# Decoder layer on one core: a quarter of the next batch's fp8 rounding moved from steps 1 to 6 of a group to its step 8

## The chip, the cores and the metric

One core of a Trainium2 chip runs the whole kernel in one launch. The metric is the device time of one execution in microseconds (us). The engines are named as in the profile: PE is TensorE's matmuls and PEld its weight loads, DVE is VectorE, ACT is ScalarE, POOL is GpSimd, SP is SyncE, which here only issues DMAs. PEclk is TensorE's granted clock, 1.00 being 2.4 GHz and 0.50 being 1.2 GHz.

## The reference, cut to what matters

The layer has a causal self attention, a second attention and a mixture of experts, each added to its input and followed by a layer norm. The change is in the second attention, whose projections take inputs rounded to fp8:

```python
def _div_clamp_fp8(x, scale):
    y = jnp.clip(x.astype(jnp.float32) / scale, -FP8_MAX, FP8_MAX)
    y = y.astype(jnp.bfloat16).astype(jnp.float32)
    return _fp8_roundtrip(y)
def _fp8_linear_pertensor(x, wq, w_scale, in_scale):
    xq = _div_clamp_fp8(x, in_scale)
    return jnp.einsum('bsi,oi->bso', xq * in_scale, wq) * w_scale
...
ln_out = _ln(hidden_states, ln_w, ln_b)          # (4, 512, 512)
q, k, v, qx = ...  # four of these linears of ln_out, each with its own in_scale
core = _gqa(q, k, v); xout = _gqa(qx, kx, vx)    # 8 groups of 2 heads, head size 128
catq = _div_clamp_fp8(concat(core, xout), proj_smooth)
return einsum(catq, wproj) * (proj_in_scale * proj_w_scale)
```

## The kernel before

The second attention runs 32 groups one after the other: 4 batches (b) times 8 groups of heads (g). Each group's loop has ten steps, `i` from 0 to 9. In each step every engine has its own list of work, written by hand, and the engines wait for each other on semaphores. An engine works its list strictly in order, so whatever stands ahead in the list delays all that stands behind.

Within one group `it` the engines compute the scores and outputs of this group and, beside them, prepare the next group `f = it + 1`:

- steps 0 to 8: PE makes scores (L871), DVE takes the row maxima (L1351), ACT the exponentials (L583), DVE divides (`normal`, L1377 and L1379), PE turns the tiles (L902), ACT copies them (L471), PE multiplies with the values (`attend`, L915). PE also projects the next group's queries, keys and values (L845), and DVE takes their statistics (`tile_stats`, `pair_scales`, L1301 to L1316) with one power on POOL in between (L387). DVE scales four output blocks of the group (`output`, L1372); the block called `output(0)` is scaled in step 8.
- after step 9: on DVE `last_normed` (L1324, four instructions, it normalises the last token block of the next group), `output(1)` (L1372), `fp8_bits` on the whole output of the group (L1159 to L1174), `opening` (L1358, L1360, L1351) and then four additions of the projected output (L1448). On PE `attend(5)`, `attend(6)`, `unit(f, 0)`, `attend(7)`, the other five units (L867, L864, transposes of the next group's normalised heads, which ACT reads out with L569), `opening` (the first scores of the next group, L871) and the output projection (16 matmuls, L996).
- PE's `unit(f, 0)` waits for two normalisations of the last blocks: ACT's (`normed`, L560, semaphore `z_u`) and DVE's `last_normed` (semaphore `z_d`).

The fp8 input `xq` of the *next batch* is made a quarter at a time by `quantised(b + 1, k)`, k = 0 to 3, in the groups g = 3 to 6 of batches 0 to 2, so in 12 of the 32 groups. It is a generator: four scalings (L1115), then the five operations of `fp8_bits` (L1159, L1162, L1165, L1169, L1174). `beside(i)` is called at the end of DVE's list of each step; there `next(spare, None)` runs the generator up to its next `yield`. So step 1 issues the four L1115, and steps 2 to 6 one operation each. Its input `lnT` comes from ACT a group earlier (`token_turned`, step 6); its output is first read by PE in group 7 of the batch, at step 0, and the semaphore `yq_ok` is also waited for by ACT's `token_turned` two quarters later. For batch 0 the four quarters are made before the first group, each as one run of the generator.

Of the kernel before, what the change touches and what calls it, by code (L numbers as in the profile page):

```python
# [81 lines left out]
def build(nc, a):  # L82
# [229 lines left out]
    with nc.Block() as block:  # L312
# [713 lines left out]
        def _(dve):  # L1026
# [54 lines left out]
            def token_stats(b, n):  # L1081
                if n == 0:
                    dve.wait_ge(s[f"x1_in{b % 3}"], (b // 3 + 1) * 16)
                else:
                    d.wait()
                norm_stats(xs[b % 3], s["var_x"])

            def token_normed(b, n):
                dve.wait_ge(s["rstd_x"], 2 * b + n + 1)
                dve.wait_ge(s["zT_ps"], b * K)  # L1090
                for j in range(J):
                    if n == 0:
                        d(normed(xs[b % 3], xs[b % 3], j))
                    else:
                        ins = normed(zln, xs[b % 3], j)
                if n == 1:
                    ins.then_inc(s["zln_ok"], 1)

            def row_stats(b):
                norm_stats(xs[b % 3], s["var_r"])  # L1100

            def row_normed(b):
                dve.wait_ge(s["rstd_r"], b + 1)
                for j in range(J):
                    ins = normed(xs[b % 3], xs[b % 3], j)
                ins.then_inc(s["zr2_ok"], 1)

            def quantised(b, k):

                dve.wait_ge(s["zT_ok"], b * K + k + 1)  # L1110
                dve.wait_ge(s["yq_ok"], b * K + k)
                if k == 0:
                    dve.wait_ge(s["kv_ps"], max(b - 1, 0) * G * NP)
                for q in range(4):
                    d(v.tensor_scalar(yq[:, q * S:(q + 1) * S], lnT[:, k % 2, :], inv_in[:, q, k:k + 1], FP8_MAX,  # L1115
                                      ALU.mult, ALU.min))
                yield 0
                d.wait()
                yield from fp8_bits(yq, eq, xq[:, b % 2, :, k, :], s["yq_ok"])

            def router_scores(b):
                dve.wait_ge(s["lg_ps"], b + 1)
                v.tensor_copy(lg.rearrange("p j e -> p (j e)"), bank[7][:, 0:J * E]).then_inc(s["lg_ok"], 1)
# [32 lines left out]
            def fp8_bits(y, e, out, done):  # L1156


                d(v.tensor_scalar(y, y, -FP8_MAX, None, ALU.max))  # L1159
                yield 1  # L1160
                d.wait()
                d(v.tensor_scalar(e.bitcast(U16), y.bitcast(U16), EXP_BITS, None, ALU.bitwise_and))  # L1162
                yield 2
                d.wait()
                d(v.tensor_scalar(e, e, FP8_TINY, FP8_MAGIC, ALU.max, ALU.mult))  # L1165
                yield 3
                d.wait()

                d(v.tensor_tensor(y, y, e, ALU.add))  # L1169
                yield 4  # L1170
                d.wait()
                if len(out.shape) == 3:
                    y, e = (m.rearrange("p (n c) -> p n c", n=4) for m in (y, e))
                v.tensor_tensor(out, y, e, ALU.subtract).then_inc(done, 1)  # L1174
# [153 lines left out]
            def context_stats(f):  # L1328
                dve.wait_ge(s["kvx_ps"], f + 1)
                d(v.bn_stats(stB[0:SC, 0, :], bank[7][0:SC, 0:GD]))  # L1330
                dve.wait_ge(s["vx_ok"], f)
                variances(CTX, 1, lambda: v.tensor_copy(svx, bank[7][0:SC, GD:2 * GD]).then_inc(s["svx_ok"], 1),
                          lambda: None)

            def context_values(f):

                dve.wait_ge(s["svx_ok"], f + 1)
                v.tensor_copy(vx, svx).then_inc(s["vx_ok"], 1)
# [25 lines left out]
            def group(it, front):  # L1364

                b, g = divmod(it, G)
                f = it + 1

                def output(n, done, count):

                    dve.wait_ge(done, count)
                    v.tensor_scalar(yb[:, n * S:(n + 1) * S], bank[7][:], inv_smooth[:, g * NY + n:g * NY + n + 1], FP8_MAX,  # L1372
                                    ALU.mult, ALU.min).then_inc(s["y_ok"], 1)

                def normal(m):
                    dve.wait_ge(s["pB_ok"], it * NS + m + 1)
                    d(v.reciprocal(mx[:, 3, m:m + 1], mx[:, 2, m:m + 1]))  # L1377
                    d.wait()
                    v.tensor_scalar(pB[:, m % 2, :], pB[:, m % 2, :], mx[:, 3, m:m + 1], None,  # L1379
                                    ALU.mult).then_inc(s["pn_ok"], 1)  # L1380

                rows_now, tokens_now = b > 0, b + 1 < B
                spare = iter(())
                if tokens_now and 3 <= g <= 6:
                    spare = quantised(b + 1, g - 3)
                if rows_now and g == 7:
                    spare = router(b - 1)

                def beside(i):
                    if rows_now and g == 0 and i == 1:  # L1390
                        row_stats(b - 1)
                    if rows_now and g == 0 and i == 3:
                        row_normed(b - 1)
                    if tokens_now and g == 0 and i == 5:
                        token_stats(b + 1, 0)
                    if tokens_now and g == 0 and i == 8:
                        token_normed(b + 1, 0)
                    if tokens_now and g == 1 and i == 1:
                        token_stats(b + 1, 1)
                    if tokens_now and g == 1 and i == 3:  # L1400
                        token_normed(b + 1, 1)
                    if rows_now and g == 6 and i == 2:
                        router_scores(b - 1)
                    if i > 0:
                        next(spare, None)

                for i in range(NS + 2):
                    if i == 0:
                        row_max(it, 1)
                        normal(0)  # L1410
                    if front and i == 0:
                        context_stats(f)
                    if 2 <= i < NS:
                        row_max(it, i)
                    if 2 <= i <= NS:
                        normal(i - 1)
                    if i == 0:
                        dve.wait_ge(s["xe_ok"], it + 1)
                        d(v.tensor_reduce(mx[:, 5, :], sxr, AX.X, ALU.add))
                        d.wait()  # L1420
                        d(v.reciprocal(mx[:, 6, :], mx[:, 5, :]))
                        d.wait()
                        v.tensor_tensor(sxr, sxr, mx[:, 6, :].unsqueeze(2).to_broadcast([P, NS, SC]),
                                        ALU.mult).then_inc(s["xn_ok"], 1)
                    if i in (3, 4):
                        output(i - 1, s["oB_ps"], it * 2 + (i - 2))
                    if i == 8:
                        output(0, s["oT_ps"], it * NS + J)
                    if front and i == 0:
                        context_normed(f)  # L1430
                    if front and i in (1, 2, 6, 7):
                        tile_stats(f, (1, 2, 6, 7).index(i))
                    if front and i in (3, 8):
                        pair_scales(f, (3, 8).index(i))
                    if front and i == 5:
                        context_values(f)
                    beside(i)
                if front:
                    last_normed(f)
                output(1, s["oT_ps"], (it + 1) * NS)  # L1440
                dve.wait_ge(s["y_ok"], (it + 1) * NY)
                dve.wait_ge(s["pr_ps"], it * J)
                list(fp8_bits(yb, eb, cat.rearrange("p n c -> p (n c)"), s["cat_ok"]))
                if front:
                    opening(f)
                for j in range(J):
                    dve.wait_ge(s["pr_ps"], it * J + j + 1)
                    v.scalar_tensor_tensor(out=xs[b % 3][:, j, :], in0=bank[j % 2][:], scalar=cproj[:, 0:1], in1=xs[b % 3][:, j, :],  # L1448
                                           op0=ALU.mult, op1=ALU.add).then_inc(s["pr_ok"], 1)
                dve.wait_ge(s["pr_ok"], (it + 1) * J)  # L1450
# [408 lines left out]
```

## Time and profile before

| | us |
|---|---|
| median of three runs | 2861.95 (2857.02 to 2875.63) |
| the profiled execution's own time | 2854.94 |
| its span, from the first to the last instruction | 2853.1 |
| mean granted TensorE clock in it | 0.86 |

The span begins with the self attention (until about 700 us), then the 32 groups of the second attention follow (about 794 to 2460 us), then the experts. All rows are from the one profiled execution, and times in them count from the start of its span.

### The profile page before, as it was taken

The page shows a single profiled execution, that of the slowest core. Times are in us where ns is not written, and L with a number is a line of the kernel's source. Part 1 is how long each engine was busy: PE and PEld are TensorE (multiplying, and loading weights), DVE is VectorE, ACT ScalarE, POOL GpSimd, SP SyncE. Part 2 cuts the span into 40 slices and gives each one's busy share as a digit, 9 for nine tenths or more (in the row PEclk, how much of TensorE's full clock was granted, in tenths as well). Part 3 has the DMA queues.
Part 4 walks back from the last instruction along what each step waited for, and adds up shares of the span by engine and source line. Part 5 has one row for each costly group of instructions (what it writes and reads, how often), then busy time and mean ns, then how long its engine had stood idle before and what let it go on. Part 6 is the DMA issues. An engine that isn't in the chain of part 4 may idle for free. (4 is left out here: it accounts for less than half of the span.)

```text
span 2853.1 us, 40851 instructions
## 1 busy us (share of the span) xinstructions
PE 2173.2 (76%) x15202; PEld 1363.1 (48%) x15210; DVE 1742.5 (61%) x4651; ACT 1009.3 (35%) x2059; POOL 504.7 (18%) x453
## 2 busy tenths in 40 slices
PE   3766767675489888888888888998898988546772
PEld 1332323232366656566666566666666665312220
DVE  6556464654576777686776785776766666451124
ACT  1333324232134434344444344344344343111112
POOL 3305050230011111010100110010010100024453
PEclk9676767767689999999998998999999999668886
DMA  4212020011111112121121231111121110479997
GB/s 118 63 45 67 1 74 23 15 45 56 66 45 45 60 45 67 62 89 60 45 57 48 63 112 38 45 47 58 47 91 58 46 44 8 156 276 297 323 272 226
DMA packets 62522, 242.77 MB, mean 85 GB/s; under 512 B 8512, under 2 KB 13248, under 8 KB 50944
## 3 DMA queue, kind: packets, MB, share of 16 engines
q1 hardware_dynamic: 31632, 158.77, 15.3%
q0 software_dynamic: 17824, 54.08, 8.6%
q10 hardware_dynamic: 12880, 27.41, 3.0%
q8 instruction: 120, 1.97, 0.3%
q14 instruction: 66, 0.54, 0.1%
HBM read 220.43 MB, written 42.88 MB: 92 GB/s over the span
## 5 line engine op out<-in xcount | busy, mean ns | idle before, releaser
L471 ACT ACTIVATE region<-ps 128x512 f32<-128x512 f32 (+3 forms) x408 | 238.5, 599 | 595.2 <-PE ps L902 336.2
L845 PE MATMUL ps<-heavy 128*128 128x256 f16 (+1 forms) x4096 | 372.4, 247 | 43.2 <-issue 22.3
L387 POOL TENSOR_TENSOR region<-region,mhalf 128x10 f32<-128x10 f32 (+1 forms) x96 | 147.1, 1532 | 1456.6 <-DVE region L1288 1456.6
L871 PE MATMUL ps<-region 128*128 128x512 f32 (+1 forms) x1024 | 366.3, 493 | 22.8 <-ACT region L569 21.2
L845 PEld LDWEIGHTS ps<-heavy 128*128 128x128 f16 x4096 | 319.2, 98 | 123.2 <-issue 52.7
L583 ACT ACTIVATE region<-ps,region 128x512 f32<-128x512 f32 x256 | 178.4, 697 | 275.3 <-DVE region L1351 274.7
L915 PEld LDWEIGHTS ps<-region 128*128 128x128 f32 x2048 | 248.6, 192 | 38.6 <-issue 30.4
L915 PE MATMUL ps<-region 128*128 128x128 f32 x2048 | 263.0, 277 | 0.4 <-DVE region L1372 0.3
L1351 DVE TENSOR_REDUCE region<-ps 128x1 f32<-128x512 f32 x256 | 175.5, 686 | 86.1 <-PE ps L871 86.1
L664 PE MATMUL ps<-region 32*128 32x384 f16 (+3 forms) x1536 | 140.4, 389 | 105.8 <-DVE region L1204 75.5
L560 ACT ACTIVATE region<-ps,region 128x128 f32<-128x128 f32 x512 | 189.6, 471 | 83.1 <-DVE region L1316 83.1
L871 PEld LDWEIGHTS ps<-region 128*128 128x128 f32 x1024 | 175.4, 234 | 56.6 <-ACT region L569 30.2
L1224 DVE SCALAR_TENSOR_TENSOR region<-region 128x768 f32<-128x768 f32 (+1 forms) x96 | 144.2, 1502 | 94.6 <-ACT region L508 94.6
L902 PE MATMUL ps<-ident,region 128*128 128x128 f32 x1024 | 157.8, 277 | 57.3 <-DVE region L1379 54.2
L1204 DVE TENSOR_REDUCE region<-ps 128x2 f32<-128x1024 f32 (+3 forms) x128 | 101.6, 820 | 144.8 <-PE ps L712 144.8
L996 PE MATMUL ps<-heavy,region 128*128 128x512 f16 x512 | 153.2, 458 | 20.9 <-DVE x L1448 8.0
L902 PEld LDWEIGHTS ps<-ident,region 128*128 128x128 f32 x1024 | 114.3, 141 | 100.9 <-DVE region L1379 88.2
L569 ACT ACTIVATE region<-ps,hln 128x512 f32<-128x512 f32 x192 | 130.5, 712 | 71.6 <-PE ps L867 69.0
L1372 DVE TENSOR_SCALAR region<-ps,inv_smooth 128x512 bf16<-128x512 f32 x128 | 95.8, 748 | 91.2 <-PE ps L915 81.9
L504 ACT ACTIVATE region<-ps 128x768 f32<-128x768 f32 (+1 forms) x96 | 84.7, 882 | 188.3 <-PE ps L706 170.4
L867 PE MATMUL ps<-ident,region 128*128 128x128 f32 x640 | 98.1, 285 | 66.8 <-ACT region L569 41.2
L664 PEld LDWEIGHTS ps<-region 32*128 32x128 f16 x1536 | 59.9, 113 | 154.1 <-issue 107.6
(241 smaller groups left out, 3315.8 us busy)
## 6 DMA issues: line engine op xcount, KB each, us to landing
heavy<-wbd SPq DMA_DIRECT2D x32, 1536.0 KB, 6.3
heavy<-in_w1v1T SPq DMA_DIRECT2D x32, 1536.0 KB, 10.1
heavy<-in_wprojT POOLq DMA_DIRECT2D x32, 512.0 KB, 4.9
region<-in_wkvxT SPq DMA_DIRECT2D x32, 512.0 KB, 3.6
region<-in_w2a ACTq DMA_DIRECT2D x29, 512.0 KB, 5.1
wbd<-heavy POOLq DMA_DIRECT2D x8, 1536.0 KB, 5.4
region<-in_w2b ACTq DMA_DIRECT2D x29, 256.0 KB, 6.1
heavy<-in_wbT POOLq DMA_DIRECT2D x8, 768.0 KB, 6.8
```

What stands on the lines that cost most here:

```text
L387: nc.gpsimd.tensor_tensor(out, in_, mhalf[0:out.shape[0], 0:n], ALU.pow).then_inc(done, 1)
L471: nc.scalar.activation(out, in_, ACT.Copy, scale=scale).then_inc(done, 1)
L560: ins = nc.scalar.activation(zu[:, j, u, :], src, ACT.Identity, scale=rB[:, j // 2, c:c + 1], bias=nB[:, j // 2, c:c + 1])
L583: nc.scalar.activation(pB[:, i % 2, :], bank[5 + i % 2][:], ACT.Exp, bias=mx[:, 1, i:i + 1], accum_out=mx[:, 2, i:i + 1]).then_inc(s["pB_o ...
L664: mm(out, halves[rows, g, part1, blk1], halves[rows, g, part2, blk2], start=first, stop=False, skip_group_check=True)
L845: last = mm(out, xq[:, f // G % 2, q, k, blk], wb[:, f % 2, part, k, c:c + w], start=(n == 0), stop=(n == 7))
L871: return mm(out, uf[:, q, blk], uf[:, k, 0:w], start=True, stop=True)
L902: last = nc.tensor.transpose(bank[3 + i % 2][:, t * P:(t + 1) * P], pB[:, i % 2, t * P:(t + 1) * P], ident[:])
L915: last = mm(bank[7][:, blk], vB[:, it % 2, t, :], pt[:, t, blk], start=(t == 0), stop=(t == J - 1))
L996: last = mm(bank[j % 2][:], cat[:, n, j * P:(j + 1) * P], wproj[:, it % 2, n * D:(n + 1) * D], start=(n == 0), stop=(n == NY - 1))
L1224: v.scalar_tensor_tensor(out=p, in0=p, scalar=EXP_RATIO, in1=e2[:, m % 2, :].rearrange("p (h s) -> p h s", h=2)[:, :, 0:w], op0=ALU.mult, ...
L1351: v.tensor_reduce(mx[:, 1, i:i + 1], bank[5 + i % 2][:], AX.X, ALU.max, negate=True).then_inc(s["max_ok"], 1)
```

## The change

The generator is no longer spread over the steps. In groups 3 to 6 its whole run, nine DVE instructions, is issued at the end of DVE's list of step 8, after `normal(7)`, `output(0)` and `pair_scales(f, 1)`, and ahead of `last_normed(f)`. The instructions, their operands and their semaphores are the same, and no other engine's list changes.

```diff
@@ -1381,8 +1381,6 @@
                 rows_now, tokens_now = b > 0, b + 1 < B
                 spare = iter(())
-                if tokens_now and 3 <= g <= 6:
-                    spare = quantised(b + 1, g - 3)
                 if rows_now and g == 7:
                     spare = router(b - 1)
@@ -1401,6 +1399,8 @@
                     if rows_now and g == 6 and i == 2:
                         router_scores(b - 1)
+                    if tokens_now and 3 <= g <= 6 and i == 8:
+                        list(quantised(b + 1, g - 3))
                     if i > 0:
                         next(spare, None)
```

## Rows read from the trace of the kernel before

**Rows 1.** The page's first part: busy time of each engine

```profile
PE 2173.2 (76%) x15202; PEld 1363.1 (48%) x15210; DVE 1742.5 (61%) x4651; ACT 1009.3 (35%) x2059; POOL 504.7 (18%) x453
```

**Rows 2.** Windows, groups 3-6, batches 0-2: length, busy PE, PEld, DVE, ACT, POOL, PEclk

```profile
954.10:1157.50 203.40, 175.22 (x1275) 126.14 (x1273) 156.41 (x454) 89.06 (x199) 21.63 (x16) 1.00 0.18 53
1362.20:1577.90 215.70, 192.53 (x1318) 138.16 (x1317) 157.04 (x455) 90.54 (x202) 21.26 (x16) 0.94 0.17 50
1788.30:2007.90 219.60, 197.48 (x1318) 140.89 (x1317) 157.14 (x454) 90.53 (x202) 21.25 (x16) 0.91 0.17 49
```

**Rows 3.** Timeline, DVE, groups 2 and 3 of batch 1 (start, length, instruction)

```profile
1311.44 0.67 DVE L1419 TENSOR_REDUCE region<-region 128x8 f32<-128x512 f32 x1
...
1340.68 0.75 DVE L1372 TENSOR_SCALAR region<-ps,inv_smooth 128x512 bf16<-128x512 f32 x1
...
1362.19 0.67 DVE L1419 TENSOR_REDUCE region<-region 128x8 f32<-128x512 f32 x1
...
1391.62 0.74 DVE L1372 TENSOR_SCALAR region<-ps,inv_smooth 128x512 bf16<-128x512 f32 x1
...
1413.14 0.67 DVE L1419 TENSOR_REDUCE region<-region 128x8 f32<-128x512 f32 x1
```

**Rows 4.** Timeline, DVE, the last quarter of batch 0 in one run

```profile
739.92 1.67 DVE L1115 TENSOR_SCALAR heavy<-heavy,inv_in 128x512 bf16<-128x512 f32 x4
...
746.21 0.28 DVE L1330 BATCH_NORM_STATS2 region<-ps 64x6 f32<-64x128 f32 x1
```

**Rows 5.** Timeline, all engines, end of group 5 of batch 0

```profile
1086.26 2.94 PE L915 MATMUL ps<-region 128*128 128x128 f32 x24
...
1087.35 1.37 DVE L1324 TENSOR_SCALAR region<-ps,region 128x128 f32<-128x128 f32 x4
1087.46 2.20 ACT L560 ACTIVATE region<-ps,region 128x128 f32<-128x128 f32 x6 [0.57 <-DVE region L1316]
...
1089.72 0.66 PE L867 MATMUL ps<-ident,region 128*128 128x128 f32 x4 [0.52 <-ACT region L560]
1090.21 1.06 PE L915 MATMUL ps<-region 128*128 128x128 f32 x8
...
1095.63 2.86 PE L871 MATMUL ps<-region 128*128 128x512 f32 x18 [0.67 <-ACT region L569]
...
1098.52 0.69 DVE L1358 TENSOR_REDUCE region<-ps 128x8 f32<-128x512 f32 x1 [1.76 <-PE ps L871]
...
1102.33 1.61 DVE L1448 SCALAR_TENSOR_TENSOR x<-ps,cproj,x 128x512 f32<-128x512 f32 x2 [0.47 <-PE ps L996]
```

**Rows 6.** Timeline, PE and DVE, ends of groups 4 and 6 of batch 1

```profile
1452.74 5.38 PE L871 MATMUL ps<-region 128*128 128x512 f32 x18 [0.67 <-ACT region L569]
...
1458.15 0.69 DVE L1358 TENSOR_REDUCE region<-ps 128x8 f32<-128x512 f32 x1 [4.29 <-PE ps L871]
...
1463.01 1.61 DVE L1448 SCALAR_TENSOR_TENSOR heavy<-ps,cproj,heavy 128x512 f32<-128x512 f32 x2 [0.69 <-PE ps L996]
...
1467.66 0.67 DVE L1419 TENSOR_REDUCE region<-region 128x8 f32<-128x512 f32 x1
...
1569.06 0.69 DVE L1358 TENSOR_REDUCE region<-ps 128x8 f32<-128x512 f32 x1 [3.64 <-PE ps L871]
```

**Rows 7.** Timeline, PE, before the first group

```profile
773.59 3.92 PE L867 MATMUL ps<-ident,region 128*128 128x128 f32 x16 [6.91 <-ACT region L560]
...
780.37 5.38 PE L871 MATMUL ps<-region 128*128 128x512 f32 x18 [0.57 <-ACT region L569]
```

**Rows 8.** Windows: PEclk before the first group and at two group ends

```profile
760.00:766.00 6.00, 6.00 (x55) 4.95 (x54) 1.78 (x8) 1.41 (x5) 0.00 (x0) 0.76 0.01 3
...
773.00:793.00 20.00, 16.35 (x50) 10.30 (x51) 3.23 (x6) 6.84 (x13) 0.00 (x0) 0.50 0.00 0
1090.00:1104.00 14.00, 10.99 (x66) 6.92 (x65) 10.08 (x13) 5.45 (x9) 0.00 (x0) 1.00 0.00 1
...
1452.30:1462.60 10.30, 9.86 (x30) 5.81 (x31) 4.93 (x7) 2.06 (x5) 0.00 (x0) 0.50 0.00 0
```

## Prediction, made before the changed kernel had run

> **What bounds the kernel now.** I began with the page's engine totals: PE is busy 76% of the span and DVE 61% [rows 1]. No engine is saturated, so the order of the waits decides, and it has to be read where the change acts. These are the 12 groups 3 to 6 of batches 0 to 2. The windows over them give 203.4, 215.7 and 219.6 us, together 638.7 [rows 2], or 50.9, 53.9 and 54.9 us a group for the same work. What differs is the granted clock: 1.00, 0.94 and 0.91. DVE is busy 156 to 157 of these us, PE 175 to 197.
>
> The reader should then compare two neighbouring groups of batch 1. Group 2 turns tokens as group 3 does, but rounds nothing. From the first row of a group (L1419, step 0) to `output(0)` in step 8 it takes 1340.68 - 1311.44 = 29.24 us; group 3, with the nine instructions spread over steps 1 to 6, takes 1391.62 - 1362.19 = 29.43 [rows 3]. So some 6.3 us of DVE work cost the path 0.2 us there. DVE has that much slack in steps 1 to 6, and PE and the other waits set the pace.
>
> The end of a group is another stage. The timeline of batch 0, group 5 [rows 5] reads: PE ends `attend(4)` to `attend(6)` at 1086.26 + 2.94 = 1089.20 and then stands still. DVE's `last_normed` ends at 1087.35 + 1.37 = 1088.72, ACT's last normalisation (L560) at 1089.66, and 0.06 us later `unit(f, 0)` starts (L867, 1089.72). From there everything hangs together: `attend(7)` stands behind `unit(f, 0)` on PE, `output(1)` waits for `attend(7)`, then come the other units, each through ACT, the opening (to 1098.49) and the output projection. Nothing in this chain has slack for a late `unit(f, 0)`; DVE's `last_normed` itself has 1089.66 - 1088.72 = 0.94 us.
>
> **Part 1: what steps 1 to 6 gain.** The trace bounds it by 0 (if the PE wait beside it stays) and, by the pair above, 0.2 us. I take 0.2: 12 x 0.2 = 2.4 us. The nine instructions hold no DMA, and the changed list moves past none. The block's own waits (`lnT` written a group earlier, `yq_ok`, the projections of the batch before) are met long before step 8, and its readers are step 0 of group 7 or later, so nobody waits for its result.
>
> **Part 2: what step 8 pays.** The same nine instructions in one run are in the trace: the last quarter of batch 0 starts at 739.92 and the next, independent instruction at 746.21 [rows 4], so 6.3 us. Behind them on DVE are `last_normed`, `output(1)`, `fp8_bits`, the opening and the additions; `pair_scales`, which ACT needs, stands ahead and is not delayed. `last_normed` ends at 1088.72 + 6.3 = 1095.0 on this group's clock, `unit(f, 0)` starts at 1095.1 instead of 1089.72: 5.4 us later. Only the 0.94 us of slack hide part of the block (without that cover it would be 6.3). 12 x 5.4 = 64.8 us.
>
> **Part 3: the clock.** PE then stands still from 1089.20 to 1095.1, 5.9 us. The trace has an idle time of nearly that length ahead of the same instructions: 6.91 us before the units of the first group [rows 7]. From 773 to 793 the granted clock is 0.50 [rows 8]: sixteen L867 took 3.92 us (four of them 0.66 at full clock, [rows 5]) and the opening 5.38 (2.86). At the end of an ordinary group the clock stays at 1.00 in one case (1090 to 1104) and falls to 0.50 in another (1452.3 to 1462.6) [rows 8]; batch 1's group 3 at full clock lasts 1413.14 - 1362.19 = 50.95 us, its group 4 with the fall 1467.66 - 1413.14 = 54.52 [rows 3, 6]. So one fall at the opening costs 3.6 us, and some groups of before pay that already. With 5.9 us of idle every one of the 12 should fall, and earlier, ahead of the units.
>
> The price of a fall has two ends. Lower: 3.6, the fall as the trace has it. Upper: half clock from the first unit to the projection. The first group took 780.37 + 5.38 - 773.59 = 12.2 us from the first unit to the end of the opening [rows 7]; with eight matmuls of `attend(7)`, 1.06 us at full clock and so 2.1 at half, it is 14.3, against 1098.49 - 1089.72 = 8.8 at full clock [rows 5]: 5.5. From the opening's end seen by DVE (L1358) to the last addition (L1448) the half clock took 1464.62 - 1458.15 = 6.5 us against 1103.94 - 1098.52 = 5.4 [rows 5, 6]: 1.1 more, 6.6 in all. I take 5.4. The clock came back amid dense projections after another long wait (0.76 from 760 to 766 [rows 8]); `unit(f, 0)`, `attend(7)` and three units follow each other densely too and may bring it back, whereupon the sparse last units let it fall again at the opening as in the slow groups. The dense part at half clock costs about 1.8 (estimated within 0 and the 2.2 by which its 2.2 us at full clock grow), the second fall 3.6.
>
> The Trainium skill ("TensorE: Matmul & The Clock Gate", section "HAM oscillation — how this bites in real kernels") prices such a fall as the throttled time x (1 - 1.2/2.4), so half of it. For the 10.3 us of the slow group that would be 5.1 us, where the group's length shows 3.6, as part of the stretch is waiting that no clock shortens. By the page the five groups at full clock would pay 1.5 us more each and the result would be 7.5 us higher; the sum here goes by the measured 3.6.
>
> The falls already paid come off. Five of the 12 groups run at full clock (all four of batch 0, whose window shows 1.00, and batch 1's group 3): 5 x 5.4 = 27.0. Five have the fall of 3.6 (groups 4 and 5 of batch 1, 3 to 5 of batch 2): 5 x 1.8 = 9.0. The two groups 6 of batches 1 and 2 have a shorter one: DVE's wait for the opening is 3.64 us there, between 1.76 at full clock and 4.29 with the fall [rows 5, 6], so I count (3.64 - 1.76)/(4.29 - 1.76) x 3.6, about 2.6: 2 x 2.8 = 5.6. Together 41.6 us.
>
> **Sum.** 64.8 - 2.4 + 41.6 = 104.0 us. The profiled execution took 2854.94, so 2958.9. The median of the runs is 7.0 us above it. I read that as two falls more somewhere in the 32 groups; in 12 of them the fall is now fixed, so I add 20/32 of it, 4.4: **2963 us**.
>
> **The rivals.**
> 1. *The fall costs only 3.6 in all:* the clock falls during the idle time and is back for most of the units. Then part 3 is 5 x 3.6 + 2 x 1.0 = 20.0 and the time 2941.7. For it: ACT's copies pace the units anyway. Against: rows 7, where the units ran long.
> 2. *The half clock holds throughout,* 6.6 a group: 5 x 6.6 + 5 x 3.0 + 2 x 4.0 = 56.0, time 2977.7. For it: rows 7, where it held for 20 us.
> 3. *The longer wait puts the fall where it is free,* and units and opening run at full clock. Then the 12 groups save the falls paid now, 5 x 3.6 + 2 x 2.6 = 23.2: 2854.9 + 64.8 - 2.4 - 23.2 = 2894. Against: the units at 0.50 in rows 7 and 8.
> 4. *Faster:* steps 1 to 6 are bound by DVE once the nine instructions are out of the way of the row maxima and divisions, which ACT and PE wait for in every step. This decides if more than 5.4 us a group come back there; all 6.3 would give 12 x (6.3 - 5.4) = 11 us, so 2844. Against: 0.2 us between groups 2 and 3.
> 5. *No difference:* PE reaches `unit(f, 0)` late for another reason, and the block hides there: 2862. Against: PE is idle 0.52 us just ahead of `unit(f, 0)`, not late.
>
> **How the numbers follow.** Forecast 0.53, rival 1 0.20, rival 2 0.15, rival 3 0.07, rival 4 0.02, rival 5 0.03. A run can shift by some falls in the 20 other groups (the runs of before are 19 us apart), so the range goes from rival 1 less 17 to rival 2 plus 12, 2925 to 2990, and leaves out rivals 3 to 5 and a little more. About 1% is what a measurement of this kernel can tell from no change: slower 0.95 (the forecast and rivals 1 to 3, rival 3 being 1.1% over the median), same 0.03, faster 0.02.
>
> **What the changed profile would show.** Steps 1 to 6 of the 12 groups: from L1419 to `output(0)` 0.2 us less, not several. The nine instructions in one row of some 6.3 us between L1316 and L1324. PE idle for 5.5 to 6.5 us ahead of `unit(f, 0)`, released by DVE L1324, not ACT L560. PEclk 0.50 in units and opening of all 12 groups, the opening at about 5.4 us. Groups of some 61 us. The forecast fails if the idle time is much under 5 us, if the clock stays at 1.00 (rival 3), or if the steps ahead shrink by microseconds (rival 4).

## The result and the profile after

The changed kernel takes 2947.71 us (median of four runs, 2934.18 to 2956.64) against 2859.48 for the kernel before: a ratio of 1.0294, 95% interval 1.0261 to 1.0328. It is slower, as forecast, and by 88 us where 2963 us (104 us over the profiled execution, and 4.4 for the median) was predicted. The median of before is of four runs here, one more than above. The profiled execution took 2947.79 us, 92.9 more than that of before.

The windows over the 12 changed groups (length, busy PE, PEld, DVE, ACT, POOL, then PEclk) answer to [rows 2]:

```profile
954.40:1192.90 238.50, 194.36 (x1275) 140.24 (x1273) 159.84 (x454) 89.30 (x199) 20.13 (x16) 0.89 0.15 45
1396.70:1639.90 243.20, 199.44 (x1319) 145.32 (x1317) 160.03 (x455) 90.66 (x202) 20.12 (x16) 0.89 0.15 44
1850.10:2097.20 247.10, 204.78 (x1318) 148.49 (x1317) 160.03 (x454) 90.70 (x202) 20.13 (x16) 0.87 0.15 43
```

Together 728.8 us against 638.7, so 90 of the 92.9 us are there; the other 3 lie outside these groups. DVE is busy for the same 160 us a batch; the clock is down to 0.87 to 0.89, where it was 1.00, 0.94 and 0.91. Of batch 1's groups 2 and 3, which answer to [rows 3], DVE's timeline has (start, length, instruction):

```profile
1345.97 0.67 DVE L1419 TENSOR_REDUCE region<-region 128x8 f32<-128x512 f32 x1
...
1375.22 0.74 DVE L1372 TENSOR_SCALAR region<-ps,inv_smooth 128x512 bf16<-128x512 f32 x1
...
1396.73 0.67 DVE L1419 TENSOR_REDUCE region<-region 128x8 f32<-128x512 f32 x1
...
1425.97 0.74 DVE L1372 TENSOR_SCALAR region<-ps,inv_smooth 128x512 bf16<-128x512 f32 x1
```

Both groups now need 29.24 us up to `output(0)`: the rounding that left steps 1 to 6 gave back 0.19 us. The end of a group is another picture. This is group 3 of batch 2, all engines, for [rows 5]:

```profile
1880.13 2.94 PE L915 MATMUL ps<-region 128*128 128x128 f32 x24
...
1881.13 0.17 DVE L1316 SCALAR_TENSOR_TENSOR region<-region 128x10 f32<-128x10 f32 x1
1881.24 1.68 DVE L1115 TENSOR_SCALAR heavy<-heavy,inv_in 128x512 bf16<-128x512 f32 x4
1881.34 2.21 ACT L560 ACTIVATE region<-ps,region 128x128 f32<-128x128 f32 x6 [0.58 <-DVE region L1316]
...
1886.40 1.22 DVE L1174 TENSOR_TENSOR heavy<-heavy 128x2048 f16<-128x2048 bf16 x1
1887.54 1.36 DVE L1324 TENSOR_SCALAR region<-ps,region 128x128 f32<-128x128 f32 x4
```

PE ends its matmuls at 1883.07, ACT its normalisation at 1883.55; DVE works on the block for 6.3 us (1881.24 to the start of L1324 at 1887.54), and `last_normed` ends at 1888.90. PE alone, from there on, with its idle time in brackets:

```profile
1889.00 1.09 PE L867 MATMUL ps<-ident,region 128*128 128x128 f32 x4 [5.93 <-issue]
1889.88 1.92 PE L915 MATMUL ps<-region 128*128 128x128 f32 x8
1891.59 1.70 PE L867 MATMUL ps<-ident,region 128*128 128x128 f32 x8
1893.52 0.65 PE L867 MATMUL ps<-ident,region 128*128 128x128 f32 x4 [0.23 <-ACT region L569]
1895.04 0.66 PE L867 MATMUL ps<-ident,region 128*128 128x128 f32 x4 [0.87 <-ACT region L569]
1895.63 0.27 PE L864 MATMUL ps<-ident,region 64*128 64x64 f32 x1
1896.57 5.38 PE L871 MATMUL ps<-region 128*128 128x512 f32 x18 [0.67 <-ACT region L569]
```

`unit(f, 0)` starts 0.10 us behind `last_normed` (the profile puts the wait down to "issue"; the time of L1324 shows whom it waited for), after 5.93 us of idle where before it was 0.52. The first units run at half clock (four L867 in 1.09 us, not 0.66), those from 1893.52 on at full clock, the opening again at half clock. The windows say the same (PEclk is the third number from the end):

```profile
1885.50:1892.00 6.50, 3.00 (x14) 3.03 (x15) 3.53 (x7) 0.78 (x1) 0.00 (x0) 0.55 0.01 3
1892.50:1895.50 3.00, 1.90 (x13) 1.39 (x11) 2.86 (x5) 2.22 (x3) 0.00 (x0) 0.93 0.00 0
1896.00:1905.50 9.50, 8.93 (x27) 5.50 (x28) 3.99 (x7) 2.19 (x5) 0.00 (x0) 0.52 0.00 0
```

But not every group falls twice. In group 4 of batch 0 the first units are slow and the opening is not:

```profile
1053.47 1.08 PE L867 MATMUL ps<-ident,region 128*128 128x128 f32 x4 [5.89 <-issue]
...
1060.87 2.86 PE L871 MATMUL ps<-region 128*128 128x512 f32 x18 [0.67 <-ACT region L569]
```

To tell waiting from clock, each group is cut at the start of `unit(f, 0)`. The part ahead of it (from L1419) shows what is late, the part behind it (to the next L1419) what the clock does; the latter is 17.25 us at full clock. The cut holds for these two kernels because PE works ahead of `unit(f, 0)` at full clock in both: its busy time there is 364.2 us before and 363.7 us after, and the clock's fall lies in the wait. For the 12 groups, in order, in us:

| | ahead, mean | behind |
|---|---|---|
| before | 34.07 | 17.3 17.3 17.3 17.3, 17.3 20.8 20.9 19.5, 21.0 21.0 20.9 19.5 (mean 19.16) |
| after | 39.23 | 21.6 18.8 22.5 21.2, 18.8 22.4 22.5 21.2, 22.6 22.6 22.6 21.2 (mean 21.50) |

In sums, 470.8 - 408.8 = 62.0 us are lateness of `unit(f, 0)` (5.17 a group), and 258.0 - 229.9 = 28.1 us lie behind it (2.34 a group). The other 19 groups with a `unit(f, 0)` are together 1 us shorter.

### The profile page after: what moved, and what is told of

Same layout as the page of the kernel before. It is cut to its first block and busy times, and to the rows that moved or that the text cites. A ratio compares the mean times of both kernels' runs of the same rounds, so it can differ in the third digit from the quotient of the medians.

```text
span 2946.0 us, 40859 instructions
## 1 busy us (share of the span) xinstructions
PE 2206.4 (75%) x15210; PEld 1391.0 (47%) x15210; DVE 1751.4 (59%) x4651; ACT 1010.7 (34%) x2059; POOL 501.0 (17%) x453
## 5 line engine op out<-in xcount | busy, mean ns | idle before, releaser
L845 PE MATMUL ps<-heavy 128*128 128x256 f16 (+1 forms) x4096 | 372.4, 247 | 45.2 <-ACT region L560 22.9
L871 PE MATMUL ps<-region 128*128 128x512 f32 (+1 forms) x1024 | 372.1, 501 | 22.8 <-ACT region L569 21.2
L915 PEld LDWEIGHTS ps<-region 128*128 128x128 f32 x2048 | 258.9, 198 | 38.6 <-issue 30.4
L915 PE MATMUL ps<-region 128*128 128x128 f32 x2048 | 273.3, 283 | 0.4 <-DVE region L1372 0.3
L867 PE MATMUL ps<-ident,region 128*128 128x128 f32 x640 | 111.5, 313 | 129.0 <-issue 70.8
L871 PEld LDWEIGHTS ps<-region 128*128 128x128 f32 x1024 | 180.0, 240 | 57.8 <-ACT region L569 30.8
L902 PE MATMUL ps<-ident,region 128*128 128x128 f32 x1024 | 157.9, 277 | 53.0 <-DVE region L1379 49.6
L996 PE MATMUL ps<-heavy,region 128*128 128x512 f16 x512 | 156.4, 466 | 18.4 <-DVE region L1174 5.6
L902 PEld LDWEIGHTS ps<-ident,region 128*128 128x128 f32 x1024 | 114.3, 141 | 96.2 <-DVE region L1379 83.5
L867 PEld LDWEIGHTS ps<-ident,region 128*128 128x128 f32 x640 | 83.1, 161 | 151.0 <-issue 79.8
```

Of the source, the lines that this page charges most:

```text
L845: last = mm(out, xq[:, f // G % 2, q, k, blk], wb[:, f % 2, part, k, c:c + w], start=(n == 0), stop=(n == 7))
L867: last = nc.tensor.transpose(bank[n % 2][:, j * P:(j + 1) * P], zu[:, j, n, :], ident[:])
L871: return mm(out, uf[:, q, blk], uf[:, k, 0:w], start=True, stop=True)
L902: last = nc.tensor.transpose(bank[3 + i % 2][:, t * P:(t + 1) * P], pB[:, i % 2, t * P:(t + 1) * P], ident[:])
L915: last = mm(bank[7][:, blk], vB[:, it % 2, t, :], pt[:, t, blk], start=(t == 0), stop=(t == J - 1))
L996: last = mm(bank[j % 2][:], cat[:, n, j * P:(j + 1) * P], wproj[:, it % 2, n * D:(n + 1) * D], start=(n == 0), stop=(n == NY - 1))
```

## The experiments

The theory: the block costs because it stands ahead of `last_normed`, which has 0.94 us of slack (lateness), and because PE's wait lets the clock fall (price behind `unit(f, 0)`). The rivals: a run of nine dependent instructions costs its time in any place; the clock has no part, or is the larger part.

**Where the block stands.** The same block, first behind `last_normed`, then at step 1:

```diff
-                    if tokens_now and 3 <= g <= 6 and i == 8:
-                        list(quantised(b + 1, g - 3))
...
                 if front:
                     last_normed(f)
+                if tokens_now and 3 <= g <= 6:
+                    list(quantised(b + 1, g - 3))
```

> The nine instructions as one block, but behind last_normed and ahead of output(1). Theory (the price is the late unit(f, 0), and the clock that falls in PE's wait for it): unit(f, 0) starts as early as before, PE's wait ahead of it is 0.5 us again, and the block has to pass through output(1) and the output's rounding instead. DVE waits there 2.6 us for attend(7) and 1.8 us for the opening at full clock, so of 6.3 us about 2 us show in each of the 12 groups at full clock and none where the opening runs at half clock: 2860 to 2890 us. Rival (nine dependent instructions in one run cost their 6.3 us or more wherever they stand): no better than the changed kernel, about 2948 us.

Measured: 2869.95 us, ratio to the kernel before 1.0006 (0.998 to 1.0033). In group 4 of batch 0:

```profile
1039.72 1.66 DVE L1115 TENSOR_SCALAR heavy<-heavy,inv_in 128x512 bf16<-128x512 f32 x4
1040.81 0.66 PE L867 MATMUL ps<-ident,region 128*128 128x128 f32 x4 [0.51 <-ACT region L560]
...
1052.13 0.69 DVE L1358 TENSOR_REDUCE region<-ps 128x8 f32<-128x512 f32 x1 [0.68 <-PE ps L871]
```

PE waits 0.51 us again, and behind the block DVE still waits 0.68 us for the opening, here at half clock (4.29 in [rows 6]). The medians are 3.8 us apart, which is within the runs' spread; the 12 groups of the profiled execution take 647.1 us, 8 more than before. So `last_normed` ahead of the block saves nearly the whole loss. But the place is not free. In seven groups the opening is at half clock, as in seven of before, and the part behind is no longer than in those (19.5 to 21.0 us). In the other five, as in group 3 of batch 0, the opening is at full clock; there DVE's rounding of the output is late, PE waits 1.98 us ahead of the projection (L996), the clock falls, and the part behind takes 19.9 to 20.0 us, 2.6 to 2.8 more than with the full clock throughout (about 2 were expected):

```profile
993.50 2.86 PE L871 MATMUL ps<-region 128*128 128x512 f32 x18 [0.67 <-ACT region L569]
998.34 5.33 PE L996 MATMUL ps<-heavy,region 128*128 128x512 f16 x16 [1.98 <-issue]
```

```profile
999.00:1002.00 3.00, 3.00 (x9) 1.06 (x8) 2.04 (x4) 1.38 (x3) 0.00 (x0) 0.51 0.00 0
```

The block is cheap here in part because so many groups pay for a fall anyway. Then the block at step 1:

```diff
-                    if tokens_now and 3 <= g <= 6 and i == 8:
+                    if tokens_now and 3 <= g <= 6 and i == 1:
```

> The nine instructions as one block at the end of step 1. Theory: last_normed is not late by the block, PE's wait ahead of unit(f, 0) stays 0.5 us, but the row maxima and divisions of steps 2 and 3 come some 5 us late, PE waits for them, and DVE's later waits (about 2 us in step 6, under 1 us elsewhere) give a part back: 3 to 5 us a group, 2890 to 2920 us. Rival (a block costs the same in any step): unit(f, 0) 5 us late as well and the clock falls in PE's wait, about 2948 us.

Measured: 2910.74 us, 1.0147 (1.0092 to 1.0201). `unit(f, 0)` is 4.3 us late in the mean of the 12, but PE's wait just ahead of it is 0.52 us as before: the lateness is made in the steps. In group 4 of batch 0 DVE's next row maximum waits out the block, and PE waits for what follows from it:

```profile
1012.09 1.65 DVE L1115 TENSOR_SCALAR heavy<-heavy,inv_in 128x512 bf16<-128x512 f32 x4
...
1017.22 1.23 DVE L1174 TENSOR_TENSOR heavy<-heavy 128x2048 f16<-128x2048 bf16 x1
...
1018.36 0.68 DVE L1351 TENSOR_REDUCE region<-ps 128x1 f32<-128x512 f32 x1
```

```profile
1020.96 0.63 PE L902 MATMUL ps<-ident,region 128*128 128x128 f32 x4 [2.54 <-ACT region L471]
```

PE has such a wait, 2.44 to 2.54 us, in all 12 groups. In group 4 of batch 0 and group 4 of batch 2 the clock stays at 1.00 up to `unit(f, 0)`, which comes 2.4 to 2.5 us late. In the other ten the clock falls behind the wait, and `unit(f, 0)` comes 3.7 to 7.5 us late. Group 3 of batch 1 is one of them (two L871 took 1.02 us at full clock):

```profile
1402.16 0.73 PE L807 MATMUL ps<-ident,x 128*128 128x128 f32 x4 [2.45 <-ACT region L471]
...
1403.55 1.91 PE L871 MATMUL ps<-region 128*128 128x512 f32 x2
```

The windows from L1419 to `unit(f, 0)` of group 4 of batch 0 and of groups 3 and 6 of batch 1 show the lateness with the clock:

```profile
1009.23:1045.35 36.12, 29.85 (x237) 22.35 (x236) 27.33 (x93) 16.23 (x39) 5.03 (x4) 1.00 0.24 72
1390.53:1428.34 37.81, 31.89 (x241) 23.59 (x240) 27.31 (x93) 16.80 (x40) 5.04 (x4) 0.95 0.24 70
1555.52:1598.68 43.16, 37.76 (x265) 27.82 (x263) 27.48 (x94) 15.56 (x38) 5.03 (x4) 0.88 0.21 62
```

So the 52 us lost ahead of `unit(f, 0)` are not waiting alone. With 2.45 us in every group, as in the two at full clock, they would be some 29 (an estimate from those two); the other 23 would be the clock's. Behind `unit(f, 0)` the mean is 18.75 us, not 21.50. The block costs half of what it costs in the changed kernel, again as a wait and a fall of the clock behind it, at another place.

**How much slack there is.** Only the last two instructions at step 8:

```diff
+                    if tokens_now and 3 <= g <= 6:
+                        if 1 <= i <= 4:
+                            next(spare, None)
+                        if i == 8:
+                            list(spare)
+                    elif i > 0:
-                    if i > 0:
                         next(spare, None)
```

> Only the last two of the nine instructions (2.5 us) at step 8, the others spread over steps 1 to 4. Theory (last_normed has 0.95 us of slack, beyond it unit(f, 0) is late by what is added): unit(f, 0) 1.3 to 1.5 us later than before, PE's wait ahead of it 2.0 us, 12 x 1.4 = 17 us, with falls of the clock as often as before or somewhat more: 2870 to 2900 us. Rival (the slack is as large as DVE's wait for attend(7), 2.6 us): nothing is late, 2860 us.

Measured: 2892.86 us, 1.0104 (1.0048 to 1.016). Group 4 of batch 0:

```profile
1041.80 2.94 PE L915 MATMUL ps<-region 128*128 128x128 f32 x24
1046.74 0.63 PE L867 MATMUL ps<-ident,region 128*128 128x128 f32 x4 [1.99 <-issue]
```

2.5 us of work make `unit(f, 0)` 1.49 us late, so 1.0 us is hidden: the slack that [rows 5] show, and not the 2.6 us of the rival. The part behind is 20.15 us in the mean of the 12, 1.0 above before. Behind the wait of 2.0 us none of the 12 stays at full clock (18.9 to 22.3 us), where before five did.

**What the spread rounding cost.** It is left out for batches 1 to 3, which use batch 0's inputs:

```diff
-                            last = mm(out, xq[:, f // G % 2, q, k, blk], wb[:, f % 2, part, k, c:c + w],
+                            last = mm(out, xq[:, 0, q, k, blk], wb[:, f % 2, part, k, c:c + w],
...
-                if tokens_now and 3 <= g <= 6:
-                    spare = quantised(b + 1, g - 3)
...
+                    if tokens_now and 3 <= g <= 6 and i == 6:
+                        v.memset(carrier[:], 0.0).then_inc(s["yq_ok"], 1)
```

> Leaves out the rounding of batches 1 to 3 (their projections take batch 0's inputs); one instruction of 0.06 us gives the semaphore. Theory (spread over steps 1 to 6 the nine instructions cost 0 to 0.4 us a group): groups 3 to 6 shorter by 0.2 to 0.4 us up to unit(f, 0), 2 to 5 us in all plus or minus the falls of the clock: 2845 to 2865 us. Rival (steps 1 to 6 are bound by DVE): several us a group, 2800 us or less.

Measured: 2849.62 us, 0.9935 (0.9908 to 0.9962). `unit(f, 0)` comes 0.21 us earlier than before, 2.6 us in all; this is what the whole rounding cost the path in its old place. The rest of the 16 us between the medians is not lateness: in the profiled executions the part behind is 18.68 us against 19.16, so 5.7 us in the 12. Those two executions as a whole are only 3.2 us apart, and where the rest of the 16 us lies stays open.

**The clock by itself.** PE is kept busy in its waits, with matmuls of a constant into a PSUM bank that is free there. First 46 in the wait ahead of `unit(f, 0)`, in the 12 groups of the changed kernel:

```diff
+            def spin(n):
+                for _ in range(n):
+                    mm(bank[6][:, 0:P], ident[:], ident[:], start=True, stop=True)
...
                 attend(6)
+                if b + 1 < B and 3 <= g <= 6:
+                    spin(46)
```

> The changed kernel, with 46 matmuls of a constant into a free PSUM bank between attend(6) and unit(f, 0) in the 12 groups, so that PE is busy for about 4.9 of the 5.9 us in which it waits; nothing else is changed. Theory (the late unit(f, 0) costs 5.0 us a group, the first fall of the clock 1.5 us, a second fall at the opening 2.5 to 3.7 more): unit(f, 0) starts when it does in the changed kernel, units at full clock, the fall at the opening as often as in the kernel before: 2905 to 2935 us. Rival (the clock has no part in it, the loss is all waiting): 2948 us as the changed kernel.

Measured: 2968.04 us, 1.0344 (1.0303 to 1.0384). The expectation missed, as the filling was twice as long as I had taken it to be: 92 records, 10.44 us, and `unit(f, 0)` another 4.2 us late.

```profile
986.80 10.44 PE L872 MATMUL ps<-ident 128*128 128x128 f32 x92
997.07 0.60 PE L867 MATMUL ps<-ident,region 128*128 128x128 f32 x4
```

Still the first units are at full clock, and the part behind is 18.70 us. With 22 instead of 46:

> The changed kernel with 22 matmuls of a constant in PE's wait ahead of unit(f, 0) in the 12 groups; in the run with 46 each took about 0.22 us and they made unit(f, 0) another 4 us late, 22 take 4.9 of the 5.9 us. Theory (late unit(f, 0), a first fall of the clock in PE's wait, a second at the opening): unit(f, 0) as late as in the changed kernel, no first fall, so groups of the 12 without a fall have 17.3 us behind unit(f, 0) and not 18.8, those with a fall at the opening 19.5 to 21 and not 21 to 22.6: 12 x 1.5 us off the changed kernel, more where the opening then stays at full clock, 2905 to 2932 us. Rival (all is waiting, the clock has no part): 2948 us.

Measured: 2919.09 us, 1.0205 (1.0177 to 1.0233). PE's timeline, group 4 of batch 0:

```profile
1045.15 5.08 PE L872 MATMUL ps<-ident 128*128 128x128 f32 x44
1051.20 0.63 PE L867 MATMUL ps<-ident,region 128*128 128x128 f32 x4 [0.98 <-issue]
...
1057.08 2.86 PE L875 MATMUL ps<-region 128*128 128x512 f32 x18 [0.67 <-ACT region L569]
```

The part ahead is 39.23 us, as in the changed kernel, so nothing of the lateness is gone; the part behind is 17.2 us in six groups and 18.9 to 21.0 in six. The mean went from 21.50 to 18.79: the fall in PE's wait costs 1.5 us directly (18.75 against 17.25 where nothing else falls), and the opening falls in six of the 12 groups, not in ten. By the two ratios, 1.0294 and 1.0205, that is some 25 us of the changed kernel's 88; in the 12 groups of the profiled executions it is 32.5.

The falls at the opening are laid to the last units, where PE waits 0.4 to 0.9 us at a time for ACT's copies; the kernel before pays for them too. To test that, these waits are filled in the kernel before, in every group:

```diff
                     for n in range(1, NU + 1):
+                        spin({3: 4, 4: 8}.get(n, 0))
                         unit(f, n)
+                    spin(6)
                     opening(f)
```

> The kernel before, with 4, 8 and 6 such matmuls ahead of the fourth and fifth unit and the opening of every group, where PE waits for ACT's copies; nothing else is changed. Theory (the falls at the opening come from the sparse units, and 19 of 31 groups pay 0.6 to 3.8 us for one, 50 us together): no fall at the opening in any group, every group's part behind unit(f, 0) 17.3 to 17.6 us, about 2810 us. Rival (the clock falls whatever PE does there, or the extra matmuls delay the units by as much): 2855 to 2880 us.

Measured: 2852.31 us, 0.9957 (0.9936 to 0.9978). No fall in any group, but the filling was too long again: 18.8 us behind `unit(f, 0)` in every group. The changed kernel with both of these fillings, the 46 ahead of `unit(f, 0)` as well, was expected at about 2870 us and took 2963.42, 1.0328 (1.0289 to 1.0366), as both were too long: `unit(f, 0)` came 4.2 us later than in the changed kernel, and the part behind it took 18.74 us in the mean. With half of the filling in the kernel before, `spin({3: 2, 4: 4}.get(n, 0))` and `spin(3)`:

> The kernel before with 2, 4 and 3 such matmuls ahead of the fourth and fifth unit and the opening of every group, which is what PE's waits there hold. In the run with 4, 8 and 6 the clock stayed at full in all groups, but every group's part behind unit(f, 0) took 18.8 us. Theory: 17.3 to 17.5 us in every group with no fall, against a mean of 18.9 before, so about 45 to 50 us less, 2810 to 2820 us. Rival (half as many no longer hold the clock): some groups at 19.5 to 21 us, 2835 to 2860 us.

Measured: 2811.32 us, 0.9815 (0.9792 to 0.9839): the fastest version, 136 us below the changed kernel. The windows of all groups, first this kernel, then the changed one:

```profile
794.40:2413.00 1618.60, 1453.53 (x10625) 1069.45 (x10625) 1180.31 (x3560) 701.62 (x1576) 170.26 (x133) 1.00 0.19 57
```

```profile
794.40:2512.00 1717.60, 1465.47 (x9943) 1054.10 (x9940) 1165.94 (x3497) 691.85 (x1550) 166.06 (x133) 0.93 0.18 53
```

The clock is 1.00 in the mean of 1600 us, and all 12 groups have 17.25 or 17.26 us behind `unit(f, 0)`. Group by group against the kernel before, the parts behind `unit(f, 0)` are 51.7 us shorter in sum, in 17 of the 31 groups by 2.3 to 3.8 us: these are the falls that before paid, and as much as the 52 us between the medians (the two profiled executions as a whole are 43.8 us apart). Last, the changed kernel with both, 22 ahead of `unit(f, 0)` and 2, 4 and 3 behind it:

> The changed kernel with both: 22 matmuls in the wait ahead of unit(f, 0) in the 12 groups, and 2, 4 and 3 behind it in every group. Theory: no fall in any group, so the difference to the kernel before with its units filled is the late unit(f, 0) alone, 12 x 5.2 = 62 us: 2872 to 2882 us. Rival (the clock is the larger part of the change's loss): a difference of less than 40 us.

Measured: 2869.02 us, 1.0015 (0.9998 to 1.0031). Group 4 of batch 2 now ends like this on PE, with no idle time among the units and the opening at full clock:

```profile
1897.32 0.63 PE L867 MATMUL ps<-ident,region 128*128 128x128 f32 x4 [0.98 <-issue]
...
1901.67 0.66 PE L867 MATMUL ps<-ident,region 128*128 128x128 f32 x4
...
1902.46 0.94 PE L872 MATMUL ps<-ident 128*128 128x128 f32 x6
1903.23 2.82 PE L875 MATMUL ps<-region 128*128 128x512 f32 x18
```

Both kernels at full clock differ by 2869.0 - 2811.3 = 57.7 us in the medians. In the profiled executions the 12 groups differ by 677.5 - 615.8 = 61.7 us, the other 19 by 0.1. That is the lateness alone: 5.17 us a group ahead of `unit(f, 0)`, and 0.03 less behind it. Both rivals on the clock are out. It has a part, and at 28 of 90 us not the larger one.

## Why the prediction was right, and where it was not

- *Steps 1 to 6 gain 2.4 us:* from L1419 to `output(0)` the twelve are shorter by 0.36 to 0.39 (batch 0), 0.19 to 0.20 (groups 3 to 5 of batches 1 and 2) and 0.0 (their groups 6), 2.7 us in all, and leaving out the rounding gave 2.6. The total is right. The 0.2 for every group, taken from one pair, is not; larger and smaller gains happen to cancel.
- *Step 8 makes `unit(f, 0)` 5.4 us late:* with the gain taken off 62.0 us were measured, 62.4 predicted (64.8 - 2.4), and 61.7 where nothing but this differs. The block took 6.3 us, the idle time was 5.9, both as forecast; the hidden part is the 1 us of slack that two instructions at step 8 showed too. This step was right in its mechanism and its size.
- *The clock's price, 41.6 us:* this term was mis-sized; it is 28.1. The falls that before already paid were right (23.2 us taken off, 22.9 measured). The mechanism was there, with a first fall in the wait and a second at the opening, and where both came in full (six groups, 22.4 to 22.6 us) they cost 5.2 to 5.3, for which the prediction took 5.4. The step that failed is that every one of the 12 should pay that. Two had no fall at the opening (18.8: 1.5 us), and four a shorter one (21.2 to 21.6: 3.9 to 4.4), among them the three groups 6, which were counted at the full price. Rival 1 with its 20.0 (2941.7 us) came nearer in the number, though not by its mechanism: it had one fall a group at 3.6 us, and ten groups show two. Why the opening stayed at full clock in two groups is not shown.
- *The price of a fall by rule:* the Trainium skill ("TensorE: Matmul & The Clock Gate", section "HAM oscillation — how this bites in real kernels") would take half of the throttled time. The trace does not agree with it here: the 10.3 us at half clock in [rows 8] cost the group 3.6 us, not 5.1. With the rule the result would have been 7.5 us higher than forecast, so further off.
- *The 4.4 us added for the median* were not needed: the changed kernel's median is that of its profiled execution (2947.71 and 2947.79 us).
- *Rivals 2 to 5* are out. The half clock does not hold throughout (2): between the first units and the opening it was back at 0.93, and the dearest group paid 5.3 us, not 6.6. The fall is not free (3): the first units run at half clock in all 12 groups. Rounding in steps 1 to 6 costs 0.2 us a group, so nothing large could come back there (4). PE is idle for 5.9 us and not late for another reason (5). The profile's rows were as described but for three: the wait ahead of `unit(f, 0)` is put down to "issue" and not to L1324, the units are not at half clock throughout, and the opening took 5.38 us in six of the 12 groups, 4.6 to 5.1 in four and 2.86 in two.

## What to carry to other kernels

Off-path work in an in-order list is best judged by the instruction that stands behind it. The same nine instructions cost 0.2 us a group when they were spread between others that had slack, 4.3 us as one block among those (a part of it the clock's), 5.2 us, and 2.3 more for the clock, ahead of the instruction that PE waited for, and under 1 us one line lower, where most groups paid for a fall of the clock anyway. Gathering work into one block turns many small waits into one long one, and behind a wait of PE the clock can have a second price: here behind 5.9 us, and also behind 2.0 to 2.5. A part of a group that is late may hold such a fall too, so its granted clock is read before the lateness is called waiting. Where PE's waits are short and known, a few matmuls of a constant in them can pay: 52 us here, a ratio of 0.9815. They have to fit the waits; twice as many brought 0.9957.

## What was not expected of the hardware

- A f32 matmul of a 128x128 constant took two records and about 0.23 us at full clock (22 in 5.08 us), a f32 transpose of the same shape one record, and four of them took 0.66 us. So the first fillings were twice as long as meant.
- The prediction had allowed for the clock to come back within a few dense units and to fall again at the opening (0.55, 0.93 and 0.52 in the three windows above), but not for groups in which the second fall stays away (two of 12). With nine short matmuls in the gaps of every group the clock was 1.00 in the mean of 1618 us.
- The clock fell behind waits much shorter than 5.9 us: behind 2.45 to 2.54 us in step 1 in ten groups of 12 (in the other two it stayed at 1.00), behind 1.98 us ahead of the projection in five of five, and with 2.0 us ahead of `unit(f, 0)` none of the 12 groups kept the full clock up to its end.
